# TensorE's semaphores in the edge rounds stepped by a drain behind each group of matmuls

**Profile.** How to read it: one execution, slowest core, us unless ns; L and a number is a source line. 1 busy time by engine, 2 the same in 40 slices (tenths; PEclk the granted TensorE clock), 3 DMA queues, 4 the chain that set the end, 5 groups by cost and what they waited for, 6 DMA issues and landing times. The chain is left out here.

```text
span 1493.4 us, 28827 instructions
## 1 busy us (share of the span) xinstructions
PE 1081.1 (72%) x6880; PEld 942.5 (63%) x6880; DVE 1079.1 (72%) x2701; ACT 849.1 (57%) x2637; POOL 900.7 (60%) x1014
## 2 busy tenths in 40 slices
PE   0946776666766676679995777788878888876890
PEld 0346765666665676557834676778767777765680
DVE  6447788777787777744443889888888888885547
ACT  0534676677666776534443466666667765655351
POOL 2067777777777777320016777777777777760443
PEclk9976799999999889658998999989999998986795
DMA  5544555555555555310024566666666566741001
GB/s 143 124 126 146 187 188 189 168 169 186 190 190 183 166 175 188 111 58 0 0 75 140 173 204 216 214 197 193 202 215 213 189 191 215 216 125 43 0 0 43
DMA packets 100659, 222.37 MB, mean 149 GB/s; under 512 B 34875, under 2 KB 49754, under 8 KB 97069
## 3 DMA queue, kind: packets, MB, share of 16 engines
q0 software_dynamic: 39936, 109.11, 24.8%
q1 hardware_dynamic: 58071, 109.78, 21.5%
q10 hardware_dynamic: 2518, 1.92, 0.4%
HBM read 184.73 MB, written 36.00 MB: 148 GB/s over the span
## 5 line engine op out<-in xcount | busy, mean ns | idle before, releaser
L442 POOL DMA_INDIRECT KV<-kv_table,idx x832 | 820.0, 986 | 333.1 <-issue 323.8
L690 PE MATMUL PS<-QT,OHT 128*128 x1664 | 385.6, 319 | 195.6 <-DVE OHT L928 152.8
L690 PEld LDWEIGHTS PS<-QT,OHT 128*128 128x128 f32 x1664 | 301.9, 225 | 219.0 <-issue 217.5
L691 PE MATMUL PS<-QT,OHT 128*128 x1664 | 370.1, 309 | 0.0
L571 ACT ACTIVATE AGG<-AGG,PC,RCS x832 | 321.7, 387 | 3.6 <-ACT AGG L567 3.0
L691 PEld LDWEIGHTS PS<-QT,OHT 128*128 128x128 f32 x1664 | 301.0, 226 | 0.0
L726 PE MATMUL PS<-OH,KV 128*128 128x128 f32 x1664 | 231.7, 291 | 6.9 <-ACT AGG L571 5.3
L946 DVE TENSOR_TENSOR PR<-KV,PS 128x512 f32<-128x512 f32 x208 | 140.7, 676 | 126.4 <-DMA KV<-kv_table,idx 124.6
L726 PEld LDWEIGHTS PS<-OH,KV 128*128 128x128 f32 x1664 | 216.1, 206 | 14.3 <-issue 11.2
L567 ACT ACTIVATE AGG<-PS 128x127 f32 x832 | 216.3, 260 | 1.0 <-issue 0.7
L939 DVE TENSOR_TENSOR KV<-KV,PS 128x1024 f32<-128x1024 f32 x104 | 125.6, 1208 | 84.0 <-DMA KV<-kv_table,idx 48.1
(11 more groups left out here) (152 smaller groups left out, 1351.2 us busy)
## 6 DMA issues: line engine op xcount, KB each, us to landing
REL<-rel_dram SPq DMA_DIRECT2D x52, 512.0 KB, 4.3
window_dram<-OH SPq DMA_DIRECT2D x26, 1024.0 KB
OH<-window_dram SPq DMA_DIRECT2D x52, 512.0 KB, 6.6
KV<-kv_table,idx POOLq DMA_INDIRECT x832
EA<-in_edge_batch SPq DMA_DIRECT2D x52, 256.0 KB
kv_table<-KV SPq DMA_DIRECT2D x52, 128.0 KB, 1.7
X<-in_x SPq DMA_DIRECT2D x2, 832.0 KB, 11.8
GATES<-edge_gates SPq DMA_DIRECT2D x8, 208.0 KB, 8.6
```

Of the source, the lines that this page charges most:

```text
L442: g.indirect_dma_start(KV[:, s, j, :], None, kv_table, bass.IndirectOffsetOnAxis(ap=idx[:, s, j:j + 1], axis=0)).then_inc(gathered[s][hh], 16)
L690: te.matmul(o, OHT[:, q // 2, 0, e0:e0 + P], QT[:, ds(blk, P)], start=True, stop=False)
L691: last = te.matmul(o, OHT[:, q // 2, 1, e0:e0 + P], QT[:, ds(blk + P, P)], start=False, stop=True)
```

**Timings so far.**

| | us |
|---|---|
| median of 3 runs (lowest to highest) | 1494.63 (1493.63 to 1499.79) |
| profiled execution: its time, its span | 1495.15, 1493.4 |
| TensorE matmul busy | 1081.1 (72%), 6880 |
| VectorE busy | 1079.1 (72%) |
| ScalarE busy | 849.1 (57%) |
| GpSimd busy | 900.7 (60%) |
| granted TensorE clock, mean | 0.866 |

**Computes.**

```python
# layer 1; layer 0 is the same without e, with a feed-forward part and norms of its own
q = (x @ Wq + bq).reshape(n, H, C)
k = (x @ Wk + bk).reshape(n, H, C)
v = (x @ Wv + bv).reshape(n, H, C)
e = (edge_attr @ We).reshape(-1, H, C)
k_j = k[src] + e
v_j = v[src] + e
logits = jnp.sum(q[dst] * k_j, axis=-1) / np.sqrt(C)
m = jax.ops.segment_max(logits, dst, num_segments=n)
ex = jnp.exp(logits - m[dst])
denom = jax.ops.segment_sum(ex, dst, num_segments=n)
alpha = ex / denom[dst]
agg = jax.ops.segment_sum(alpha[..., None] * v_j, dst, num_segments=n)
conv = agg.reshape(n, D) + x @ Wskip + bskip
h = _ln(conv + x, g1, b1)
ffn = jax.nn.gelu(h @ Wf1 + bf1, approximate=False) @ Wf2 + bf2
return _ln(ffn + h, g2, b2)
```

**Patch.** In the rounds the semaphore step is taken off the last matmul of each group and put on a drain instruction of TensorE that follows it. That is 11 drains in a round of layer 0 and 15 in a round of layer 1. The stages outside the rounds are as they were.

```diff
@@ queries_of @@
                         last = te.matmul(o, OHT[:, q // 2, 1, e0:e0 + P], QT[:, ds(blk + P, P)], start=False, stop=True)
-                    last.then_inc(S["qe_ready"], 1)
+                    pe.drain().then_inc(S["qe_ready"], 1)
@@ edge_part @@
-                    last.then_inc(S["e_ready"], 1)
+                    pe.drain().then_inc(S["e_ready"], 1)
@@ turn_logits @@
-                    te.transpose(logits_t, Ls[:, :], ident[:, :]).then_inc(S["lt_ready"], 1)
+                    te.transpose(logits_t, Ls[:, :], ident[:, :])
+                    pe.drain().then_inc(S["lt_ready"], 1)
@@ turn_alpha @@
-                    te.transpose(alpha_t, AL[:, :], ident[:, :]).then_inc(S["at_ready"], 1)
+                    te.transpose(alpha_t, AL[:, :], ident[:, :])
+                    pe.drain().then_inc(S["at_ready"], 1)
@@ spread_gains @@
-                    te.matmul(gain_at_d, hsel[:, :], RCD[:, :], start=True, stop=True).then_inc(S["rce_ready"], 1)
+                    te.matmul(gain_at_d, hsel[:, :], RCD[:, :], start=True, stop=True)
+                    pe.drain().then_inc(S["rce_ready"], 1)
@@ add_up @@
-                    last.then_inc(S["agg_ready"], 1)
+                    pe.drain().then_inc(S["agg_ready"], 1)
```

**Estimate beforehand.** The prediction saw a near tie in the rounds, with GpSimd's back-to-back gathers at about 20.5 us a round. It added 3 us for layer 1's path drains and 3 us for the closing rounds: +6 us, 1500.5 us, between 1493 and 1515.

**After the run.** The kernel now needs 4.6% more time.

The kernel became slower: a median of 1564.47 us (1559.68 to 1568.46, 10 runs) against 1495.07 us (1487.86 to 1500.06, 10 runs), ratio 1.0465, 95% interval 1.044 to 1.0489. Each ratio in this text is that of the means of the fast runs taken without the profiler, so it can differ a little from the quotient of the medians beside it. The forecast was 1500.5 us, in a range of 1493 to 1515 us.

A forecast was written before the change was run, and what follows sets the result against it.

The forecast's parts named there:

- the second likeliest case: Whole kernel: slower by over 0.5%, chance 0.4.
- the likeliest, no change: Whole kernel: time within 0.5% of before, chance 0.5.
- Nearly all of it lies in slack: Rounds of both layers: of 180 us of TensorE time for emptying drains, nearly all would be hidden by waiting.
- three drains of a round on the path: Layer 1, gain spread, second query group, first edge projection: about 0.65 us a round, 16 us over 25 rounds.
- The cost of a drain: TensorE, behind each group: a drain that lets the array empty would cost about 0.27 us.
- The gather waits: Layer 1: 35 us of waits that can shrink, unevenly, against 16 us of drains on the path; 3 us left.
- The 3 us for the closing rounds: Closing rounds of both layers, where no gather paces the work: drains would add 3 us.
- layer 0 would hide its 286 drains: Layer 0, 11 drains a round: VectorE has ample slack, 124.6 us of waiting for gathered rows.
- no gap behind a signalling matmul was there to be won: TensorE, between groups: the next group's first matmul already starts 0.17 us before the modelled end of the one before.

**Why the prediction was wrong.**

The main cause: a drain stops TensorE's instruction stream until the array is empty; the next group of matmuls started 0.50 us after the last pass of a query group instead of 0.11 us. Fifteen such stops a round of layer 1 make TensorE late with the edge projections that VectorE waits for (114.5 us instead of 34.4 us in the layer), and the round grows by 2.7 us, from 538.8 to 608.2 us for the gathers of the 26 rounds. With the drains kept and every semaphore stepped by the matmul again, the kernel was still 1.0426 times (1.0371 to 1.0481) as long as before, against 1.0465 with the change, so it is the hold and not a later step of the semaphore. The direction was forecast as the second likeliest case; the likeliest, no change, was wrong, in these steps:

- **"Nearly all of it lies in slack" failed.** The forecast put three drains of a round on the path, those of the gain spread, the second query group and the first edge projection, and took the other twelve of layer 1 to be hidden. With those twelve alone the kernel took 1533.85 us, 1.0275 times (1.0176 to 1.0375) the time before. They hold the sums and queries ahead of the third edge projection: from the turned logits to that projection TensorE needed 4.70 us before and 7.63 us after, with five drains in between. Before, VectorE's waits at the addition of that projection all ended with gathers (21.5 us in the layer); now it waits for the projection about 2.5 us in a round, 57.6 us in the layer. An engine that is busy for 425 of 539 us has slack only where it waits. Here most of that was in one piece of the round, behind the fourth edge projection: from 800 to 1320 us TensorE waited 31.2 us for the one-hot matrices of the next queries and 61.2 us for the softmax weights. Work that is held behind that piece, up to the third and fourth edge projections of the round, cannot use it.
- **The cost of a drain was mis-sized.** The forecast took 0.27 us, the overlap of array and weight load that is lost. Three of those would be 0.81 us a round, 20 us over 25 rounds; the sum has 0.65 us and 16 us, and does not say why. From the last pass of a query group to the next group 0.50 us passed instead of 0.11, 0.39 us more, and a second drain on the empty array took another 0.07 us there. The Trainium skill, "TensorE: Matmul & The Clock Gate", section "Step-by-step: what each phase is for", says that the sequencer does not wait for a matmul to leave the array but takes the next instruction at once; in "Perfetto Trace Analysis", section "Sequencer-only Instruction (DRAIN, etc)", it takes the next one only once the drain has executed and its semaphore update is pushed. The trace agrees with both: 0.11 us from group to group without a drain and 0.50 us with one.
- **A term was missing: the register loads.** Before each pair of query groups TensorE loads eight block numbers, 0.59 us. Without drains the queries followed the sums without a gap; behind a drain they started after 0.98 us of idle time. With the loads moved ahead of the drain it was 0.33 us, and VectorE waited 16.1 us less in the layer for the third edge projections (41.5 instead of 57.6 us). That kernel was slower still (1580.12 us), because it waited 24.6 us more for the first ones, where TensorE's clock fell in 21 of 24 rounds instead of 7.
- **The gather waits were counted as slack once for all.** The forecast set 16 us for three drains against 35 us of gather waits and left 3 us. With these three drains alone the kernel took 1508.42 us, 1.0114 times (1.0034 to 1.0194) the time before, and in its trace the gathers of layer 1 took 16.8 us longer. The gather waits did shrink, from 30.4 to 7.7 us between 820 and 1330 us, but the waits for the first edge projection grew from 34.4 to 70.7 us, over twice the 16 us. From the turned softmax weights to VectorE's the first edge addition the three drains cost 1.30 us a round (6.43 instead of 5.13 us in the mean of 24 rounds), twice the 0.65 us. Where TensorE's clock is full they cost 0.87 us (3.65 us with the other twelve alone, 4.52 us with all fifteen); the rest goes with the clock, which fell there in all 24 rounds instead of 17. Some of the delay had also been hidden behind gather waits at the same instruction, where a list of waits names only the last releaser. In the traces three and twelve drains alone added 16.8 and 32.1 us to the layer and all fifteen 69.4 us, which fits that either set uses up the same slack; the measured times of those two runs, about 17 us (5 to 29) and 41 us (26 to 56) more, are too wide to show it.
- **The 3 us for the closing rounds did not appear:** from the last gather of layer 1 to the end it was 163.4 us before and after, and from the last of layer 0 to the first of layer 1 it was 175.2 us instead of 176.6 us.
- **Right** was that layer 0 would hide its 286 drains (VectorE still waits 106.2 us for gathers at its products, 124.6 before, and the gathers of that layer take 534.5 us, 534.2 before), and that no gap behind a signalling matmul was there to be won.

**What to carry to other kernels.**

A semaphore step on the last matmul of a group left no gap in TensorE's stream here, while a drain behind the group cost it about 0.4 us and stopped everything behind it in its stream, register loads included; where the matmul can carry the semaphore, let it. When an engine is to be held at many places, follow its whole round from one wait to the next and ask for each result whether its consumer will now arrive first; busy share and a list of last waits do not show that. Slack is spent once: price changes that share it together.

**What the runs showed of the hardware that was not expected.**

The holds changed TensorE's clock, and not always to the worse. Before, TensorE waited 2.90 us for the softmax weights, until 1008.9 us, and from 1010.4 us on the granted clock was 0.56, near the lower of its two levels (1.2 GHz; 2.4 is full speed):

```profile
1009.50:1010.40 0.90, 0.90 (x9) 1.00 0.52 155
1010.40:1011.90 1.50, 1.50 (x10) 0.56 0.59 109
1012.00:1014.70 2.70, 2.70 (x10) 0.63 0.72 267
```

After, the wait at the same place was 1.05 us, and the query group behind it ran at 1.00. From the start of the turned weights to VectorE's first edge addition it was 5.30 us in that round before (1008.90 to 1014.20) and 4.52 us after (1012.10 to 1016.62), in spite of four drains on that stretch. It was not so in every round: at the lower level a pair of these query passes takes 0.64 us instead of 0.39 us, and by that sign the group fell to it in 17 of 24 rounds of layer 1 before and in 7 after. In the mean of the 24 rounds the stretch took 5.13 us before and 4.98 us after, so the clock paid for the drains there and hardly more. With the loads ahead of the drains the wait was 1.70 us, the group fell in 21 of 24 rounds and the stretch took 6.02 us in the mean, which is why a kernel with shorter gaps was slower.

The length of the wait alone does not decide it. In the changed kernel the group fell after the same wait of 1.05 us in other rounds, as in this one:

```profile
986.97 0.33 PE L712 MATMUL PS<-ident,AL 128*128 128x128 f32 x1 [1.05 <-DVE AL L1036]
...
988.55 0.63 PE L691 MATMUL PS<-QT,OHT 128*128 x2
```

With two drains behind each group the wait was 0.96 us, until 1007.4 us, and passes from 1009.3 us on took 0.64 us a pair. What does decide it was not looked into.
